# Attention on one core: two token buffers, the next batch's norm at the start of a batch, output rows added in place

### Which function is being tuned?

```python
x_kept = take_along_axis(x, top_k(layernorm_scores(x) @ w, 525))        # (8, 525, 192)
xn  = layernorm(x_kept)                                                 # first norm
qkv = xn @ qkv_w.T + qkv_b                                              # 12 heads of 16
attn = softmax((q @ k.T + q @ rel_emb[t, s]) * scale)                   # 525 x 525 a head
h   = x_kept + (attn @ v) @ out_w.T + out_b                             # residual
x2  = layernorm(h)                                                      # second norm
out = h + kan_layer(kan_layer(x2, w1), w2)                              # 192 -> 512 -> 192
```

### What was edited?

Tokens get two buffers `ht[:, b % 2]`, loaded two batches ahead. `h2` is gone: the output rows are added into `hres`, which the residual fills late in its batch, after the rows of the batch before have been stored. The second norm writes a buffer of its own, `xo`. Both norms are scaled on VectorE. The next batch's norm is worked out in steps 1 to 7, its X jobs run in steps 10 to 12 and its projections in 14 to 27. The split parts `XP` have two slots instead of three, so the third part waits for the first part's store. The first batch has no A and O jobs, second norm or result stores any more.

```diff
-    ht = sb("ht", [128, NT, D], F32)
+    ht = sb("ht", [128, 2, NT, D], F32)
+    xo = sb("xo", [128, NT, D], F32)
-    h2 = sb("h2", [128, NT, D], F32)
-    XPF = sb("XP", [HALF, 18 * T], BF16)
+    XPF = sb("XP", [HALF, 12 * T], BF16)
...
-               ("X", 0): 18, ("X", 1): 19, ("X", 2): 20,
-               ("QK", 0): 22, ("QK", 1): 23, ("QK", 2): 25, ("QK", 3): 26, ("QK", 4): 27, ("QK", 5): 28,
-               ("QK", 6): 29, ("QK", 7): 31,
-               ("D", 0): 32, ("D", 1): 33, ("D", 2): 34, ("D", 3): 35, ("D", 4): 37,
-               ("V", 0): 38, ("V", 1): 39, ("V", 2): 40,
-               ("K", 1): 2, ("K", 2): 9, ("K", 4): 13, ("K", 3): 15, ("K", 5): 16, ("K", 6): 21, ("K", 7): 24,
+               ("X", 0): 10, ("X", 1): 11, ("X", 2): 12,
+               ("QK", 0): 14, ("QK", 1): 16, ("QK", 2): 17, ("QK", 3): 18, ("QK", 4): 20, ("QK", 5): 22,
+               ("QK", 6): 23, ("QK", 7): 27,
+               ("D", 0): 28, ("D", 1): 29, ("D", 2): 31, ("D", 3): 32, ("D", 4): 33,
+               ("V", 0): 34, ("V", 1): 35, ("V", 2): 37,
+               ("K", 1): 2, ("K", 2): 9, ("K", 4): 13, ("K", 3): 15, ("K", 5): 19, ("K", 6): 21, ("K", 7): 24,
...
+    PLAN = [[job for job in IN_ORDER if not (job[0] in "AO" and b == 0) and
+             not (b == B - 1 and job[0] not in "AO" and not (job[0] == "K" and job[1] > 0))] for b in range(B)]
...
-            ins = nc.vector.tensor_tensor(h2[0:m, i0:i1, :],
+            ins = nc.vector.tensor_tensor(hres[0:m, i0:i1, :],
...
-    def norm_scale(pool, b, which):
-        src = ht if which == 0 else h2
-        pool.wait_ge(rstd_ready, norm_no(b, which))
+    def norm_scale(eng, b, which):
+        src, dst = (ht[:, b % 2, :, :], xn) if which == 0 else (hres, xo)
+        eng.wait_ge(rstd_ready, norm_no(b, which))
         for i in range(NT):
-            ins = nc.gpsimd.tensor_scalar(xn[:, i, :], src[:, i, :], moments[:, which, i, 0:1], rstd[:, i:i + 1],
-                                          ALU.subtract, ALU.mult)
+            ins = eng.tensor_scalar(dst[:, i, :], src[:, i, :], moments[:, which, i, 0:1], rstd[:, i:i + 1],
+                                    ALU.subtract, ALU.mult)
         ins.then_inc(xn_ready, 1)
...
     def part(s, k):
-        return XP[:, s, k, :, :].rearrange("p c t -> p (c t)")
+        return XP[:, s % 2, k, :, :].rearrange("p c t -> p (c t)")
...
+        if s == KHI:
+            act.wait_ge(parts_out[Q].sem, parts_out[Q].at(b, 15))
...
     def residual(pool, b):
-        pool.wait_ge(ht_in.sem, ht_in.at(b, 31))
-        pool.wait_ge(job_free, job_no(b, "O", 2) + 1)
+        pool.wait_ge(ht_in[b % 2].sem, ht_in[b % 2].at(b // 2, 31))
+        if b > 0:
+            pool.wait_ge(rows_out.sem, rows_out.at(b - 1, 63))
...
# SyncE, the turn of a batch
-                if more:
-                    sp.wait_ge(hres_ready.sem, hres_ready.at(b, 0))
-                    sp.wait_ge(xn_ready, norm_no(b, 0))
-                    load_tokens(sp, b + 1)
                 store_rows(sp, b, 5)
-                store_results(sp, b - 1)
                 load_band(sp, b, 4)
+                if b > 0:
+                    store_results(sp, b - 1)
                 store_rows(sp, b, 6)
                 load_band(sp, b, 5)
                 store_rows(sp, b, 7)
-                load_band(sp, b, 6)
+                if b + 2 < B:
+                    sp.wait_ge(hres_ready.sem, hres_ready.at(b, 0))
+                    load_tokens(sp, b + 2)
                 if more:
                     store_parts(sp, b + 1, 0)
+                    sp.wait_ge(scored.sem, scored.at(b, TSTEP))
+                    load_stack(sp, b + 1, 0, Q)
+                load_band(sp, b, 6)
                 load_band(sp, b, 7)
                 if more:
-                    sp.wait_ge(scored.sem, scored.at(b, TSTEP))
-                    load_stack(sp, b + 1, 0, Q)
                     store_parts(sp, b + 1, 1)
-                    store_rows(sp, b + 1, 0)
                     store_parts(sp, b + 1, 2)
                     load_stack(sp, b + 1, 0, KLO)
+                    load_stack(sp, b + 1, 0, KHI)
+                    store_rows(sp, b + 1, 0)
                     load_band(sp, b + 1, 0)
-                    load_stack(sp, b + 1, 0, KHI)
...
# GpSimd, before the batches
-            norm_scale(pool, 0, 0)
             repeat_tail_tokens(pool, 0)
             mask_tail_queries(pool, 0)
+            split_d(pool, 0, Q)
             shift_keys(pool, 0, 0)
             shift_keys(pool, 0, 1)
-            split_d(pool, 0, Q)
...
# GpSimd, the turn of a batch
+                if more:
+                    norm_root(pool, chain, b + 1, 0)
                 pack_tail_queries(pool, b)
                 spread_tails(pool, b)
                 spread(pool, b, 4)
                 normalise(pool, chain, b, 0)
-                residual(pool, b)
-                norm_root(pool, chain, b - 1, 1)
-                norm_scale(pool, b - 1, 1)
-                spread(pool, b, 5)
-                normalise(pool, chain, b, 1)
-                if more:
-                    norm_root(pool, chain, b + 1, 0)
-                    pool.wait_ge(rows_out.sem, rows_out.at(b, 63))
-                    norm_scale(pool, b + 1, 0)
-                split_values(pool, chain, b, 1)
-                spread(pool, b, 6)
-                normalise(pool, chain, b, 2)
+                if b > 0:
+                    norm_root(pool, chain, b - 1, 1)
                 if more:
                     repeat_tail_tokens(pool, b + 1)
+                normalise(pool, chain, b, 1)
+                spread(pool, b, 5)
+                split_values(pool, chain, b, 1)
+                if more:
+                    mask_tail_queries(pool, b + 1)
+                normalise(pool, chain, b, 2)
+                spread(pool, b, 6)
+                residual(pool, b)
+                if more:
+                    split_d(pool, b + 1, Q)
                 spread(pool, b, 7)
...
# ScalarE, splits of the next batch
-                        for f, s, at in ((split_a, Q, 27), (split_c, Q, 29), (split_a, KLO, 34), (split_c, KLO, 36),
-                                         (split_a, KHI, 36), (split_c, KHI, 38)):
+                        for f, s, at in ((split_a, Q, 19), (split_c, Q, 21), (split_a, KLO, 31), (split_c, KLO, 33),
+                                         (split_a, KHI, 33), (split_c, KHI, 35)):
...
# VectorE
+            norm_scale(dve, 0, 0)
...
-                    if n == 9:
-                        dve.wait_ge(job_free, job_no(b, "O", 2) + 1)
-                        norm_stats(dve, b - 1, 1)
-                    if n == 10:
-                        norm_moments(dve, b - 1, 1)
+                    if b > 0:
+                        if n == 10:
+                            dve.wait_ge(job_free, job_no(b, "O", 2) + 1)
+                            norm_stats(dve, b - 1, 1)
+                        if n == 11:
+                            norm_moments(dve, b - 1, 1)
+                        if n == 16:
+                            if b > 1:
+                                dve.wait_ge(rows_out.sem, rows_out.at(b - 2, 63))
+                            norm_scale(dve, b - 1, 1)
                     if more:
-                        if n == 13:
+                        if n == 1:
                             norm_stats(dve, b + 1, 0)
-                        if n == 14:
+                        if n == 2:
                             norm_moments(dve, b + 1, 0)
-                        for s, at in ((Q, 28), (KLO, 35), (KHI, 37)):
+                        if n == 7:
+                            norm_scale(dve, b + 1, 0)
+                        for s, at in ((Q, 20), (KLO, 32), (KHI, 34)):
                             if n == at:
                                 split_b(dve, b + 1, s)
...
                     norm_stats(dve, b, 1)
                     norm_moments(dve, b, 1)
+                    dve.wait_ge(rows_out.sem, rows_out.at(b - 1, 63))
+                    norm_scale(dve, b, 1)
```

More of the change, by code:

```diff
@@ L463, in attention @@
     kl = sb("kl", [HALF, 2, T], F32)
-    XPF = sb("XP", [HALF, 18 * T], BF16)
-    XP = XPF[:, :].rearrange("p (s k c t) -> p s k c t", s=3, k=3, c=2)
+    XPF = sb("XP", [HALF, 12 * T], BF16)
+    XP = XPF[:, :].rearrange("p (s k c t) -> p s k c t", s=2, k=3, c=2)
     wnat = XPF[:, 0:16 * D].bitcast(F32).rearrange("p (j d) -> p j d", d=D)
@@ L508, in attention @@
     ut_out, zt_in = Count(sem("ut_out"), 16, 16), Count(sem("zt_in"), 16 * PACK, 16)
-    ht_in = Count(sem("ht_in"), 32)
+    ht_in = [Count(sem(f"ht_in{i}"), 32) for i in range(2)]
     hres_ready = Count(sem("hres_ready"), 1, 1)
@@ L528, in attention @@
     stack_in = [Count(sem(f"stack_in{i}"), 16 * 18) for i in range(2)]
-    rows_out = Count(sem("rows_out2"), 16 * 4, 16)
+    rows_out = Count(sem("rows_out2"), 16 * 4)
     setup_in = sem("setup_in")
@@ L546, in attention @@
     AT_STEP = {("A", 0): 3, ("A", 1): 4, ("A", 2): 5, ("O", 0): 6, ("O", 1): 7, ("O", 2): 8,
```

(80 more changed lines are left out.)

### What did one profiled run look like?

One profiled execution on the slowest core, in us unless ns is written; L12 is line 12 of the kernel. 1 busy time (PEld: TensorE's weight loads), 2 busy tenths in 40 slices (PEclk: granted clock), 3 DMA queues, 4 the chain that ended last, 5 costly groups with the idle time before them and its releaser, 6 DMA issues. The chain is left out here.

```text
span 2391.0 us, 43720 instructions
## 1 busy us (share of the span) xinstructions
PE 1918.0 (80%) x16840; PEld 1437.0 (60%) x16840; DVE 1967.0 (82%) x3270; ACT 1510.2 (63%) x2231; POOL 627.3 (26%) x914
## 2 busy tenths in 40 slices
PE   0311348898989898989874899999999999999978
PEld 0211247777777676777752466666666666666655
DVE  5997147778787877777865499999999999999997
ACT  4422236666767676767655477777777778777773
POOL 1233625555545555554411000000000000000001
PEclk9655679999999998999986999999999999999998
DMA  4255373838383746565603000000000000000000
GB/s 135 98 124 169 75 141 89 167 89 171 99 170 97 154 110 141 117 143 117 145 18 141 1 6 11 6 11 6 16 11 6 16 11 6 11 6 11 11 1 15
DMA packets 198436, 171.50 MB, mean 72 GB/s; under 512 B 23093, under 2 KB 194054, under 8 KB 197014
## 3 DMA queue, kind: packets, MB, share of 16 engines
q1 hardware_dynamic: 192097, 163.74, 29.0%
q0 software_dynamic: 4608, 4.66, 0.7%
q10 hardware_dynamic: 1525, 0.31, 0.1%
HBM read 98.26 MB, written 70.36 MB: 71 GB/s over the span
## 5 line engine op out<-in xcount | busy, mean ns | idle before, releaser
L1647 PE MATMUL L<-W2S,E 128*128 128x384 f16 x2112 | 524.6, 328 | 22.0 <-DVE low L1732 11.7
L1649 PE MATMUL L<-W2S,E 128*128 128x192 f16 x2112 | 519.5, 247 | 0.0
L1718 DVE TENSOR_TENSOR E<-E,SP 128x3072 f16<-128x3072 f16 x242 | 434.4, 1799 | 0.0
L981 DVE SCALAR_TENSOR_TENSOR PTL<-TB,PTH 128x512 f16<-128x512 f32 (+1 forms) x496 | 299.7, 612 | 102.4 <-ACT PTH L974 96.0
L956 ACT ACTIVATE P<-S,least 128x512 f32<-128x512 f32 x408 | 278.1, 682 | 133.1 <-DVE P L1005 130.9
L1626 PE MATMUL L<-E,W1S 128*128 128x384 f16 x1056 | 346.0, 328 | 15.3 <-DVE E L1718 12.5
L974 ACT ACTIVATE PTH<-TB 128x512 f16<-128x512 f32 (+1 forms) x496 | 266.2, 537 | 137.8 <-PE TB L766 125.2
L1627 PE MATMUL L<-E,W1S 128*128 128x384 f16 x1056 | 345.9, 328 | 0.0
L1628 PE MATMUL L<-E,W1S 128*128 128x384 f16 x1056 | 345.8, 327 | 0.0
L1005 DVE TENSOR_SCALAR_CACHE_REDUCE P<-S,least_tail 128x512 f32<-128x512 f32 x408 | 301.6, 739 | 17.6 <-issue 17.2
L1647 PEld LDWEIGHTS L<-W2S,E 128*128 128x128 f16 x2112 | 207.5, 98 | 163.6 <-DVE E L1718 15.0
(11 more groups left out here) (265 smaller groups left out, 4136.8 us busy)
## 6 DMA issues: line engine op xcount, KB each, us to landing
skew_dram<-U SPq DMA_DIRECT2D x64, 480.0 KB, 5.9
Z<-skew_dram SPq DMA_DIRECT2D x64, 480.0 KB, 4.4
QKS<-parts_dram SPq DMA_DIRECT2D x288, 98.4 KB, 5.2
parts_dram<-XP SPq DMA_DIRECT2D x24, 590.6 KB, 4.7
ST<-in_L_ffn_w_dram SPq DMA_DIRECT2D x4, 1536.0 KB, 18.5
ST<-in_L_ffn_w_dram SPq DMA_DIRECT2D x2, 3072.0 KB, 16.9
w_dram<-W2S SPq DMA_DIRECT2D x2, 3072.0 KB, 13.5
W2S<-w_dram SPq DMA_DIRECT2D x2, 3072.0 KB, 13.7
```

The costliest lines, as they stand in the source:

```text
L981: nc.vector.scalar_tensor_tensor(PTL[0:rows, k % 2, 0:cols], turned_bank(k, rows, cols), PSCALE, PTH[0:rows, k % 2, 0:cols], ALU.mult, ALU ...
L1647: nc.tensor.matmul(L2[:, o:o + 2 * D], E[:, slot(u, m), 0, k, t], w, start=(m == 0 and k == 0), stop=False)
L1649: last = nc.tensor.matmul(L2[:, o + D:o + 2 * D], E[:, slot(u, m), 1, k, t], W2S[:, :, m * CP + k, 0, :], start=False, stop=last_k)
L1718: nc.vector.tensor_tensor(out, at, by, ALU.mult).then_inc(basis_ready, 1)
```

### How fast was the old version?

| what | value |
|---|---|
| median of the timed runs | 2392.56 us |
| the profiled execution's own time | 2392.79 us |
| its span | 2391.0 us |
| PE busy | 1918.0 us (80%) |
| DVE busy | 1967.0 us (82%) |
| ACT busy | 1510.2 us (63%) |
| POOL busy | 627.3 us (26%) |
| attention steps, first to last | about 326 to 1236 us |

### What did the forecast say?

It took TensorE, fed step by step by VectorE and ScalarE, to set attention's time. Seven batches' 28 us, about 6 us from the first batch and 3.5 us at the end made 37.5 us: 2355 us, range 2332 to 2381.

### Did it help?

Faster: a run takes 1.0% less time than it did.

The changed kernel takes 2364.16 us (median of 4 runs, 2363.16 to 2368.56) against 2389.87 us for the kernel before (median of 4, 2385.30 to 2392.66, its three earlier runs among them): a ratio of 0.9899, 95% interval 0.9876 to 0.9921. The profiled execution took 2363.74 us; its span went from 2391.0 to 2362.0 us, 29.0 us less.

What follows compares the result with a forecast made beforehand.

Steps and rivals of the forecast that it cites:

- The path of the hole: First norm in each attention batch: GpSimd waits 2.06 us for stores, scales 4.97 us; TensorE then waits 2.57 us.
- The hole in steps 9 to 25: Attention, 813 to 843 us: TensorE idles about 8 us per batch; at some 9.1 of 10 busy, 5.4 us return.
- VectorE's added work: Both norms' scales moved from GpSimd: 1.4 us each, 2.8 us more per batch, cutting the 5.4 us gain to 4.
- A crowded VectorE as part of the hole: Attention, 813 to 823 us: VectorE does two norms' statistics and the residual adds, busy 8.50 us of 10.
- a burden on ScalarE: Rival: copies packed into steps 10 to 23, with VectorE's scales, delay TensorE; 3 us per batch, about 2405 us; slower 0.06.
- The first batch's dropped work: First batch: ten output products of 0.326 us and their transposes disappear, saving about 6 us with the waits.
- The end: At the very end the scale is on the path: 4.97 us on GpSimd against 1.4 us, saving 3.5 us.
- The start: Before the first batch: no gain, since the queries' split now stands ahead of the key shifts on GpSimd.

### Why was the prediction right, and where its terms were off?

The prediction was 2355 us, 37.5 us less than before, in a range of 2332 to 2381; measured were 2364.16 us. The direction and the range held, and the forecast gain was larger than the measured one: 28.4 us against the median that the forecast started from (2392.56), 25.7 us against the median of four (2389.87), 29.0 us by the two traced spans.

The main cause of the gain is that two waits for transfers in the middle of each batch are gone: VectorE's for the next batch's tokens (13.4 us over the batches) and GpSimd's for the rows of the batch before to be stored before it may scale the next ones (11.4 us), with what they held up behind them. A kernel with only the second buffers, what they allow to be loaded, stored or added at another time, and the first batch's dropped work took 2370.99 us against 2392.44 us. Its six middle batches took 679.2 us instead of 697.3: 18.1 us less, 113.2 us a batch instead of 116.2. TensorE was idle 11.0 us less in them and busy 7.1 us less, at a mean granted clock of 0.97 instead of 0.96. Three things in it are not told apart: the wait for tokens, the wait for stores, and the residual, which in the kernel before stood ahead of both norms on GpSimd and waited there 10.0 us for the output rows.

- **The path of the hole: GpSimd waits for stores and scales, TensorE waits for the scaled rows.** These waits were there (11.4 and 8.8 us), but the kernel with only the buffers changed gained its 18.1 us while TensorE's wait for scaled rows stayed at 7.8 us. What fell was its wait for the low halves from VectorE, 83.2 to 75.0 us. The wait for tokens on VectorE, the largest of the removed ones in sum, had no price in the prediction.
- **The hole in steps 9 to 25, said to be worth 5.4 us a batch.** It was there. With the next batch's projections left in their old steps that stretch fell from 40.95 to 35.90 us, by 5.05 us; but steps 0 to 9 grew by 1.5 us, where the norm's statistics went, so of the 5.05 us a batch kept 3.5.
- **VectorE's added work, said to take 1.4 us back, net gain 4 us.** One scale took 1.53 us, so 3.06 us of work for two. With both back on GpSimd a batch was 1.6 us shorter. The net gain of batches 1 to 6 was 21.1 / 6 = 3.5 us each, a little below 4.
- **A crowded VectorE as part of the hole.** This is shown, though not as it was read. The prediction put the adds of the output rows into the stretch from 813 to 823 us; they had ended at 811.2 us, and between the two norms' statistics VectorE waited 0.72 us for tokens. That crowding costs time is seen on the other kernels: the scales on VectorE in the old places, on top of the buffers, took 1.8 us a batch back, with VectorE 93% busy in steps 9 to 25 (97% in steps 9 to 17), and moving the norm to earlier steps gave 1.7 us, with one VectorE subtraction held up for 2.7 us in every batch of both kernels (see the end of the text). The X jobs' earlier place gave 0.6 us more, which is not settled. The earlier projections, which the prediction named only as a burden on ScalarE, came to nothing: 2.3 us lost in steps 9 to 25 and 2.3 us won after them.
- **The first batch's dropped work, said to be 6 us from ten output products.** Batch 0 took 106.0 us, 6.7 us less than the mean of the six behind it; before the change it was 1.2 us below them. That leaves 5.5 us. The count was wrong: 20 output products went (180 before, 160 after), so the term's size came out well partly by luck.
- **The end, said to be 3.5 us shorter.** It was 4.5 us shorter, and 3.8 us of this went when the scales were back on GpSimd.
- **The start, said to gain nothing.** It lost 2.0 us. The term named the split of the queries ahead of the key shifts, but set it at nothing. GpSimd waited 6.91 us for that split's input and began the key shifts at 282.37 us, where they had begun at 278.79 us, although it got to the tail tokens 2.9 us sooner (265.23 against 268.12 us). The first band was loaded 2.1 us later (323.69 against 321.58 us). This is read from the two traces; no run put the order back. The size is loose: four kernels with the same work before batch 0 had their first exponential at 330.0 to 333.7 us, against 328.1 before.
- **The last batch, missing from the sum.** It took 96.0 us instead of 92.3, at a mean granted clock of 0.96 instead of 1.00. It has no next batch's norm, X jobs or projections, so it holds none of these moved jobs. The trace of the changed kernel shows two pauses of TensorE in it, one for a band and one for VectorE's low half:

```profile
1134.05 0.33 PE L745 MATMUL S<-QKS 96*128 96x400 bf16 x1 [1.69 <-DMA Z<-skew_dram]
...
1150.10 0.20 PE L781 MATMUL O<-VS,PTH 128*128 128x49 bf16 x1 [1.32 <-DVE PTL L981]
```

After each of them TensorE was busy throughout at the lower clock level (0.50, which is 1.2 GHz), and the clock was back at 1.00 between them and behind the second:

```profile
1135.00:1138.00 3.00, 3.00 (x21) 2.76 (x20) 3.00 (x9) 1.33 (x3) 0.00 (x0) 0.50 0.28 54
1139.00:1151.00 12.00, 9.59 (x120) 8.64 (x120) 10.83 (x32) 7.87 (x16) 7.49 (x14) 1.00 0.67 184
1152.00:1155.00 3.00, 3.00 (x19) 2.60 (x17) 2.05 (x7) 1.52 (x3) 0.49 (x2) 0.50 0.30 99
1156.00:1160.00 4.00, 4.00 (x46) 3.21 (x45) 3.57 (x10) 2.77 (x5) 4.00 (x5) 1.00 0.47 131
```

With only the next batch's projections put back the last batch took 94.5 us (clock 0.98), with its X jobs put back too 96.1 us (0.96), with its norm as well 93.8 us (1.00), and with the scales on GpSimd in addition 92.5 us (1.00). Between 96.1 and 93.8 us only two things differ in this batch: the second norm's statistics and scale (steps 10 and 16 instead of 9 and 12), and the order of two jobs on GpSimd. Which of them it is was not tried.

The start and the last batch were mis-sized by 5.7 us together and the six middle batches by 3 us; batch 0, 1.0 us short of its forecast, and the end, 1.0 us over it, make up for each other. The busy time in stretches shows these sizes, for the kernel before and then for the changed one; the first row is batches 1 to 6 together, the second the last batch:

```profile
443.10:1140.40 697.30, 604.52 (x6837) 518.32 (x6835) 548.38 (x1501) 462.80 (x894) 371.61 (x576) 0.96 0.59 130
1140.40:1232.70 92.30, 80.51 (x1028) 67.92 (x1026) 79.77 (x227) 64.94 (x126) 32.50 (x67) 1.00 0.44 100
```

```profile
436.00:1112.20 676.20, 595.53 (x6846) 504.33 (x6843) 562.85 (x1561) 462.52 (x896) 299.98 (x516) 0.98 0.60 133
1112.20:1208.20 96.00, 83.15 (x1028) 70.57 (x1026) 82.23 (x232) 64.89 (x125) 27.52 (x62) 0.96 0.43 99
```

In the middle batches VectorE's work rose by 14.5 us and the time still fell by 21.1 us, so it was not the amount of VectorE's work alone that set the time there.

### What carries over to other kernels?

Take the waits out first and judge a move to another engine by itself. Here the second buffers, with the transfers and the residual that they let move, gave 18.1 us in the six middle batches; moving two 5.0 us scales from an engine with spare time to the busy one cost 1.6 us a batch in the middle, although each became three times shorter, and paid only at the start and the end, where nothing else ran. Where such work stands matters as well: the next batch's norm in steps 1 to 7 instead of 13 to 16, away from the residual adds and the other norm, was worth 1.7 us a batch.

A stretch that became shorter proves nothing until the neighbouring ones are read too: the moved projections took 2.3 us out of steps 25 to 51 and put 2.3 us into steps 9 to 25.

Moving one job can also bring instructions of two other engines together. With the X jobs late, or all of the next batch's work at its old steps, one VectorE subtraction in each batch was held up for 2.7 to 3.4 us; look for such an instruction before a difference is put down to the job that moved.

### What did the runs show of the hardware that I had not expected?

**Batches of the same program alternate in length.** In the changed kernel batches 1, 3 and 5 took 114.0 us, and 2, 4 and 6 took 111.6, 111.1 and 111.6. Busy time from 25 to 41 us after the start of batch 1 and of batch 2:

```profile
461.00:477.00 16.00, 14.08 (x131) 12.10 (x127) 11.15 (x37) 8.59 (x18) 8.10 (x16) 0.79 0.48 125
```

```profile
575.00:591.00 16.00, 14.09 (x161) 12.10 (x157) 13.90 (x45) 10.67 (x22) 8.06 (x16) 1.00 0.51 130
```

TensorE is busy as long in both, but it gets through 131 matmuls at a mean granted clock of 0.79 and 161 at 1.00. What it did before is nearly the same: in both batches it paused 0.82 us and then 1.10 (batch 1) or 1.09 us (batch 2) for VectorE's low half. After the second pause the clock was at its lower level in the one and stayed at the upper in the other:

```profile
465.01 0.20 PE L781 MATMUL O<-VS,PTH 128*128 128x49 bf16 x1 [1.10 <-DVE PTL L981]
...
578.99 0.20 PE L781 MATMUL O<-VS,PTH 128*128 128x49 bf16 x1 [1.09 <-DVE PTL L981]
```

```profile
466.00:472.00 6.00, 6.00 (x39) 5.18 (x38) 3.76 (x11) 3.09 (x6) 4.63 (x12) 0.50 0.09 27
...
580.00:586.00 6.00, 6.00 (x69) 5.25 (x68) 4.56 (x13) 4.83 (x10) 4.96 (x13) 1.00 0.51 151
```

Why it fell in every other batch was not tried; with the projections or the scales put back the regular change is gone. Over batches 1 to 6 the mean was 0.96 before the change and is 0.98 after it, so part of what the waits cost was their own length and part the slower matmuls around them; how much each, no run here separates. The Trainium skill, in "TensorE: Matmul & The Clock Gate", section "What's actually happening", states two levels, 2.4 GHz for a busy array and 1.2 GHz for an idle one; the 1.00 and 0.50 of these stretches, with 0.79 as a mix of the two, agree with it.

**A VectorE instruction was held by GpSimd's, once in a batch.** In the kernel with the next batch's work at its old steps and the scales on GpSimd, a 128x78 subtraction whose median is 0.23 us took 3.37 us. Timelines of VectorE and of GpSimd in that kernel, batch 4:

```profile
829.01 3.37 DVE L1013 TENSOR_TENSOR TL<-least,TL 128x78 f32<-128x78 f32 x1
832.31 0.74 DVE L1005 TENSOR_SCALAR_CACHE_REDUCE P<-S,least_tail 128x512 f32<-128x512 f32 x1
```

```profile
829.03 2.21 POOL L1140 TENSOR_TENSOR hres<-ht,bo 128x960 f32<-128x960 f32 x1
831.18 0.35 POOL L1054 COPY U<-DS 128x198 f32<-128x198 f32 x1
831.47 0.82 POOL L1055 COPY U<-DS 128x762 f32<-128x762 f32 x1
```

It ended with GpSimd's third instruction (831.47 + 0.82 = 832.29 us) and had started with the first. The Trainium skill, in "SBUF — State Buffer", section "Who interferes with whom", says that a VectorE instruction with two SBUF inputs contends with a GpSimd instruction that reads SBUF. This trace agrees, and the hold lasted over three instructions here.

The late residual of the change is the first of the three, and it is not a single case. In this kernel one subtraction took 2.7 to 3.4 us in each of the batches 0 to 6, and with the scales on VectorE in the old places, or with the norm early and the X jobs late, 2.7 us each time. In the changed kernel three of them in a batch took 0.96, 0.81 and 0.56 us: from 440 to 1235 us these subtractions take 29.2 us there against 23.3 before. That is 5.9 us of VectorE's time; whether part of the missing gain went there, no run shows.
